# Token sum of linear attention on VectorE, and matmuls with unread results in TensorE's pauses

**Trace summary.** How to read it: one execution, slowest core, us unless ns; L and a number is a source line. 1 busy time by engine, 2 the same in 40 slices (tenths; PEclk the granted TensorE clock), 3 DMA queues, 4 the chain that set the end, 5 groups by cost and what they waited for, 6 DMA issues and landing times. The chain is left out here.

```text
span 671.1 us, 14328 instructions
## 1 busy us (share of the span) xinstructions
PE 546.2 (81%) x4881; PEld 297.6 (44%) x4882; DVE 468.1 (70%) x856; ACT 424.4 (63%) x764; POOL 125.3 (19%) x184
## 2 busy tenths in 40 slices
PE   3995499962634999999999899999999965389991
PEld 3895399961400122222222222222222245289991
DVE  4486544428778899999999789999996046724443
ACT  1135355521611699999989678899999945455550
POOL 1000267730010000000000000000003203046651
PEclk9998599995955699999999879999999995579997
DMA  6901111121661000001010010100000000212114
GB/s 185 325 0 41 36 44 47 47 57 39 200 210 61 1 13 27 16 12 37 14 37 15 3 37 13 38 13 10 30 3 1 2 1 0 64 32 48 47 43 138
DMA packets 32605, 33.35 MB, mean 50 GB/s; under 512 B 4006, under 2 KB 27366, under 8 KB 32550
## 3 DMA queue, kind: packets, MB, share of 16 engines
q1 hardware_dynamic: 29606, 26.57, 12.7%
q0 software_dynamic: 2944, 6.04, 3.5%
HBM read 19.89 MB, written 12.45 MB: 48 GB/s over the span
## 5 line engine op out<-in xcount | busy, mean ns | idle before, releaser
L1244 DVE TENSOR_REDUCE halves<-psum 128x2 f32<-128x1024 f32 x256 | 295.4, 1215 | 22.6 <-PE psum L1313 21.6
L1275 ACT ACTIVATE probs<-psum 128x512 f32<-128x512 f32 x512 | 274.5, 595 | 39.4 <-PE psum L1300 33.4
L1345 PE MATMUL psum<-probs,vst 128*32 128x256 f32 x2048 | 166.8, 398 | 7.4 <-ACT ctxT L1285 6.0
L1313 PE MATMUL psum<-kst,qst 48*128 48x512 bf16 x512 | 154.1, 412 | 22.4 <-DVE halves L1244 11.3
L1300 PE MATMUL psum<-qst,kst 51*128 51x512 bf16 x512 | 159.3, 391 | 5.5 <-issue 3.1
L775 PE MATMUL psum<-f_xT,f_w_now 128*128 128x128 f32 x736 | 93.5, 282 | 1.7 <-DVE f_xT L690 0.9
L775 PEld LDWEIGHTS psum<-f_xT,f_w_now 128*128 128x128 f32 x736 | 89.1, 198 | 3.1 <-DVE f_xT L690 1.5
L1345 PEld LDWEIGHTS psum<-probs,vst 128*32 128x32 f32 x2048 | 41.0, 108 | 109.7 <-issue 58.2
L1300 PEld LDWEIGHTS psum<-qst,kst 51*128 51x128 bf16 x512 | 34.0, 94 | 109.2 <-ACT probs L1275 89.1
L800 POOL DMA_INDIRECT f_xin<-h_rows,f_source x46 | 44.5, 968 | 124.8 <-DVE f_dest L660 94.5
L718 ACT ACTIVATE f_w_now<-w_sb 128x1024 f32 x46 | 48.4, 1056 | 30.6 <-PE psum L775 16.5
(11 more groups left out here) (186 smaller groups left out, 467.0 us busy)
## 6 DMA issues: line engine op xcount, KB each, us to landing
w_sb<-L_ffn_w SPq DMA_DIRECT2D x1, 4096.0 KB, 13.2
qst<-q_parts SPq DMA_DIRECT2D x64, 48.0 KB
kst<-k_parts SPq DMA_DIRECT2D x32, 96.0 KB
h_rows<-H SPq DMA_DIRECT2D x8, 256.0 KB, 2.3
work<-ys SPq DMA_DIRECT2D x8, 256.0 KB, 3.7
q_parts<-parts SPq DMA_DIRECT2D x4, 384.0 KB, 3.0
k_parts<-parts SPq DMA_DIRECT2D x4, 384.0 KB, 3.4
X<-L_attn_a_x SPq DMA_DIRECT2D x2, 512.0 KB, 4.5
```

What stands on the lines that cost most here:

```text
L1244: dve.tensor_reduce(halves[:, s % 2, half, qt, 2 * pair:2 * pair + 2], bank, AX_X, ALU.max, negate=True).then_inc(dve_drained, 1)
L1275: act.activation(probs[:, a % 4, j, :], bank, ACT.Exp, scale=SCALE).then_inc(act_drained, 1)
L1313: last = pe.matmul(bank[:, j, :], qst[at:at + PROWS, s, pair, qt * P:(qt + 1) * P], kst[at:at + PROWS, b, pair, half * 512:(half + 1) * 51 ...
L1345: last = pe.matmul(VALUE_BANK[32 * h:32 * (h + 1), cols], vst[:, b, a, h, :], probs[:, a % 4, h, cols], start=(a + j == 0), stop=(a + j == ...
```

**Old kernel.**

| | before |
|---|---|
| time, median of 3 runs | 671.09 us (670.78 to 671.15) |
| profiled execution: its own time / its span | 672.93 us / 671.1 us |
| granted TensorE clock, mean | 0.894 of full |
| TensorE matmul busy | 546.2 us (81%) |
| TensorE weight load busy | 297.6 us (44%) |
| VectorE busy | 468.1 us (70%) |
| ScalarE busy | 424.4 us (63%) |
| GpSimd busy | 125.3 us (19%) |

**Reference program.**

```python
def _L0_attn_a_ref(x, Wq, Wk, Wv, Wo, bo):        # linear attention
    q = einsum('btc,dc->btd', x, Wq) * 0.1
    k = einsum('btc,dc->btd', x, Wk) * 0.1
    v = einsum('btc,dc->btd', x, Wv)
    att = einsum('bqd,bkd->bqk', q, k)
    att = att * mask - (1.0 - mask)               # causal; -1 above the diagonal
    att = att / (sum(att, axis=-1, keepdims=True) + 1e-05)
    y = einsum('bqk,bkd->bqd', att, v)
    return einsum('btc,dc->btd', y, Wo) + bo
...
x = x + attn_a(layernorm(x))                      # linear attention
x = x + ffn(layernorm(x))                         # top-1 of 8 experts, silu(a) * g
x = x + attn_b(layernorm(x))                      # softmax attention, 16 heads, its own layer norm
x = x + ffn(layernorm(x))
```

**Patch.** The token sum becomes a running sum `hsum` on VectorE: for each batch, tile by tile, the tile times its tokens' `rstd`, added to what is there. TensorE then sums `hsum` over its 128 tokens with one matmul for each batch, behind step 1 instead of between steps 0 and 1. A new helper `keep_busy` issues matmuls of 128x128 bf16 weights with 512 bf16 columns whose results nobody reads: 9 in each expert layer behind the matmuls that find the places, 9 at the start of the projection, 30 behind the output projection, and 3 ahead of each of the router's later groups in that stage.

```diff
+        def keep_busy(pe, bank, count):
+            for _ in range(count):
+                pe.matmul(bank, ones_bf[:], before_bf[:].unsqueeze(1).broadcast_to([P, 4, P]), start=True, stop=True)
...
+            hsum = sb("hsum", [P, BATCH, P])
...
-                        if inside(n + 1):
+                        if inside(n + 1, 2):
                             norm(n + 1, 1 - s)
...
                     link(dve.tensor_tensor(keep[:], before, ident, ALU.add))
-                    step(0, 0, 0)
                     dve.wait_ge(aw_in, 16 * 5)
+                    norm(1, 1)
+                    for n in range(CH):
+                        for b in range(BATCH):
+                            t = b * CH + n
+                            if n:
+                                dve.wait_ge(hsum_ready, (n - 1) * BATCH + b + 1)
+                                dve.scalar_tensor_tensor(hsum[:, b], X[:, t, :], rstd[:, t:t + 1], hsum[:, b],
+                                                         ALU.mult, ALU.add).then_inc(hsum_ready, 1)
+                            else:
+                                dve.tensor_scalar(hsum[:, b], X[:, t, :], rstd[:, t:t + 1], None, ALU.mult
+                                                  ).then_inc(hsum_ready, 1)
                     step(1, 1, 0)
...
                     step(0, 0, 0)
 
+                    step(1, 1, 0)
+
                     pe.wait_ge(norm_ready, 2)
+                    pe.wait_ge(hsum_ready, NT)
                     for b in range(BATCH):
-                        for t in range(b * CH, (b + 1) * CH):
-                            pe.matmul(TOTAL_BANK[:, b:b + 1], X[:, t, :], rstd[:, t:t + 1], start=(t == b * CH),
-                                      stop=False)
+                        pe.matmul(TOTAL_BANK[:, b:b + 1], hsum[:, b], ones[:, 0:1], start=True, stop=False)
                         last = pe.matmul(TOTAL_BANK[:, b:b + 1], ones[:], msum[:, b:b + 1], start=False, stop=True)
                     last.then_inc(total_done, 1)
-                    step(1, 1, 0)
...
                     last.then_inc(found, 1)
+                    keep_busy(pe, banks[0], 9)
                     pe.wait_ge(w2_in, 16)
...
                     def _(pe):
+                        pe.wait_ge(std_ready, 2)
+                        keep_busy(pe, banks[7], 9)
+
                         def turn(g):
...
+                        def ready(g):
+                            if g:
+                                keep_busy(pe, banks[4], 3)
+                            pe.wait_ge(x_ready, g + 1)
+
...
-                        router.on_pe(pe, lambda g: range(4 * g, 4 * g + 4), lambda g: pe.wait_ge(x_ready, g + 1))
+                        keep_busy(pe, banks[4], 30)
+                        router.on_pe(pe, lambda g: range(4 * g, 4 * g + 4), ready)
```

More of the change, by code:

```diff
@@ L279, in linear_attention @@
             total_done, total_copied = (sem(f"a_{n}") for n in ("total", "totalc"))
-            norm_ready, xb_ready, rden_ready, x_new = (
-                sem(f"a_{n}") for n in ("norm", "xb", "rden", "x_new"))
+            norm_ready, xb_ready, rden_ready, x_new, hsum_ready = (
+                sem(f"a_{n}") for n in ("norm", "xb", "rden", "x_new", "hsum"))
             T_BANK, V_BANK, G_BANK, S_BANK, _, B_BANK, O_BANK, TOTAL_BANK = banks
```

**Effect.** Change in run time: -1.5%.

The changed kernel takes 661.69 us (658.88 to 664.11, 4 runs) against 671.12 us (670.78 to 671.75, 4 runs): a ratio of 0.9851, 95% interval 0.9812 to 0.9889, or 9.4 us less. Its runs lie further apart than those of before: the fastest had a mean granted clock of 0.908, the slowest one of 0.897. The profiled execution took 661.01 us with a span of 659.2 us (before: 672.93 and 671.1), so the two traces differ by 11.9 us; a part of that is chance, as the traced execution of before took longer than each of the four runs in its median.

What follows compares the result with a forecast made beforehand. TensorE was held back by narrow matmuls in linear attention and by short stretches of work at the lower clock after pauses. Savings of 6 + 3.4 + 1 + 1 = 11.4 us gave 659.5 us, range 656 to 664.5.

Steps and rivals of the forecast that it cites:

- the token sum off TensorE's path in linear attention: Linear attention: sum on idle VectorE, about 5 us, done before TensorE finishes step 1; 6 us saved, all on the path.
- Experts: Both expert layers: nine idle-time matmuls let the first block run at the upper clock, 1.7 us each, 3.4 us saved.
- Projection: Projection's start: first pair takes 2.96 against 1.88 us; with transposes 1.5 us, of which stores downstream leave 1.
- Output: Output stage: half of the router's last 3.42 us, 1.5 us, sits at the stage's end; counted as 1 us saved.
- The discount: Output stage: 1 us counted instead of 1.5, because the clock may fall again before the router starts.
- the ways to slower: Output and linear attention: low clock, late thirty fillers, nine adding 4 us, VectorE sum no shorter; about 678 us, slower 0.04.

**Why the forecast came out right, and which step failed.**

The forecast was 659.5 us in a range of 656 to 664.5, with 93% for faster; 661.69 us was measured, 9.4 us less where 11.4 were forecast (671.09 less 11.4 is 659.7, which the forecast gave as 659.5).

**Main cause: the token sum off TensorE's path in linear attention.** The forecast put 6 us on it. With the linear-attention part alone the kernel took 662.40 us, 9.1 us less than before, and its trace reaches the first expert layer 6.7 us earlier; the whole change reaches it 7.1 us earlier in one trace and 8.0 in another. The reasoning held at each step: the 16 operations on VectorE took 4.15 us of otherwise idle time and ended before TensorE was through with step 1, and the two steps ran without a pause between. The size was a little low, because the clock could also rise earlier. In the trace of the linear-attention part alone it rose only at the end of step 1, and the product that needs the sum started 6.4 us earlier, near the 6 us of the forecast; in that of the whole change it rose within step 1, so that four of its products took 0.62 us instead of 1.06, and the product started 7.7 us earlier. The new order by itself is not enough: with step 1 put ahead of the sum, and the sum left on TensorE, the kernel took 671.07 us, no gain that could be measured (ratio 0.9978 to 1.0011). The product came 2.7 us earlier there, and more than half of that was lost again by the start of the attention. The sum on VectorE with the old order was not run, so what it gives by itself is open. That the linear-attention part alone gains 9.1 us where its stage shows 6.7 is settled only in part: in its trace the attention was shorter by 3.1 us, with 13.4 instead of 19.6 us at the lower clock, and two executions of one and the same kernel differed there by 1.6 to 1.7 us.

**Experts, forecast 3.4 us.** Nine fillers in the wait for the gathered rows were to bring the first block to the upper clock in both layers. In the first trace they did, for 1.75 and 1.98 us. But it is not sure. In the eight expert layers with fillers that were traced, the gathered rows of the third block came onto TensorE 5.19 us after the first in five, and after 6.58 to 6.88 us in three, against 6.84 to 7.49 us in the traces without fillers. In two of those three the nine fillers had run for the same 4.01 us as in a good one. The Trainium skill's page TensorE: Matmul & The Clock Gate, Part 1, says that the number of slow matmuls at a kernel's start varies from run to run of the same kernel. These traces show such a spread in the middle of a kernel: 3.60 against 2.05 us for the same 16 records in two executions.

**Projection, forecast 1 us.** Nine fillers ahead of the projection were to spare its first pair of matmuls the lower clock. From the end of the first expert layer to the first matmul of the attention it was 0.87 us less; over all traces, 43.8 to 44.4 us with fillers against 45.2 to 46.2 without. Right.

**Output, forecast a gain of 1 us: the step that failed.** Thirty fillers behind the output projection, and three ahead of each later group of the router's products, were to keep the clock up. The forecast was that half of the router's last 3.42 us would be saved, discounted because the clock might fall again before the router started. It did fall, and then the fillers did not merely save nothing: the three ahead of each later router group took 1.44 us at the lower level, in the router's own path, and the stretch grew by 2.4 us (18.27 against 15.86 us, and 15.87 us with these fillers taken out). The discount treated the fall as a smaller gain, where it turned the sign; the forecast had named the cost of these nine, 4 us, only among the ways to slower, and in no term of its sum. The clock fell behind a pause of 2.57 us between the thirty and the router; with twelve more fillers in it the stretch took 14.70 us, a gain of 1.2 us, about what was forecast.

So the sum was 2 us too large, mainly by the output term, 3.4 us from forecast to trace. In the first trace the four terms gave 7.1, 3.7, 0.9 and minus 2.4 us, together 9.3; the trace was 11.9 us shorter. Of the rest, 2.8 us lie in the attention and behind the first blocks of the second expert layer, stretches that differed by 2.7 us between two executions of the kernel before. That the time fell well inside the range is in part luck: the experts' term comes in some executions only, and a first term that was too small covered for a last one of the wrong sign. Taken together the fillers as they stand are worth nothing that could be measured: 661.69 us with all of them, 662.40 us with none. That is a gain and a loss: without those of the output stage the kernel took 657.74 us, so those of the expert layers and the projection gain 4.7 us, which were not run apart, and those of the output stage cost 4.0 us, of which the stage itself shows 2.4.

**What to carry to other kernels.**

Move narrow work that holds up the busiest engine to one that idles, and look for the order that lets the work behind it start at once; here that was most of the gain. Fillers for the clock have to run right up to the real work, and long enough: behind a pause of 2.57 us thirty of them were wasted, with no pause forty-two were not, and nine of them, some 4 us, brought the clock up in time in five of eight expert layers. Fillers between pieces of real work cost time if the clock has fallen. Judge such a filler by its own stage in two or more traces, because the clock's changes elsewhere move the whole time by as much as the filler is worth.

**What the runs showed of the hardware.**

- A TensorE that is busy without a pause can still lose its clock. With the order alone changed, one-column matmuls filled 20 to 22 us completely (2.00 of 2 us busy), and the granted clock was 0.57 in that window; the 16 records took 3.09 us after 1.84 us. In the output stage of the changed kernel, with TensorE busy 9.79 of the 10 us from 550 us on, mostly with products of eight columns, transposes and nine fillers, the clock stayed at 0.50 throughout.
- Fillers of 512 bf16 columns took 0.22 us each at a granted clock of 1.00, the level of 2.4 GHz (30 in 6.64 us), and about 0.44 us at 0.50, the level of 1.2 GHz (9 in 4.01 us). The Trainium skill's page TensorE: Matmul & The Clock Gate, Part 1, gives 215.7 and 426.7 ns from start to start for this width. The traces agree: in the changed kernel's first trace the starts of the thirty lie 215.8 ns apart in the mean, and those of the nine, behind the first two, 426 to 427 ns.
- The clock row is not to be trusted at the very start. It reads 1.00 up to 20 us in every trace, while in the kernel before the same two transposes took 0.66 us at 11.61 us, 0.67 us at 22.21 us, and 0.38 us from 30.80 us on.
- The attention's loop jumps back once, and TensorE then stands with nothing that the profile shows to wait for: 3.13 us up to 381.48 us in the first trace of before, and 2.79 to 3.19 us in all eight. The clock falls behind it, for some 10 us in one execution of the kernel before and some 7 us in another.
